# Top-2 experts of a two-block image network: products on image pairs in plain fp32, and routing weights spread through DRAM

**Profile.** How to read it: one execution, slowest core, us unless ns; L and a number is a source line. 1 busy time by engine, 2 the same in 40 slices (tenths; PEclk the granted TensorE clock), 3 DMA queues, 4 the chain that set the end, 5 groups by cost and what they waited for, 6 DMA issues and landing times.

```text
span 404.5 us, 7796 instructions
## 1 busy us (share of the span) xinstructions
PE 346.0 (86%) x2889; PEld 215.8 (53%) x2889; DVE 266.4 (66%) x782; ACT 176.2 (44%) x325; POOL 162.0 (40%) x165
## 2 busy tenths in 40 slices
PE   0177788996479999999999999999776999999995
PEld 0167787975354655655655545566453444444442
DVE  6978436458769787687785885996624455565563
ACT  1154324321154554555555644445523445545441
POOL 7965145024746745634320033699910800000000
PEclk9999669757569999999999999999969999999999
DMA  6320000000000000000000000000000000000001
GB/s 214 92 54 2 1 1 2 2 0 0 1 2 0 2 1 2 1 1 2 2 0 1 2 1 3 2 2 2 0 2 0 2 28 28 28 27 27 7 24 52
DMA packets 10345, 6.21 MB, mean 15 GB/s; under 512 B 6104, under 2 KB 10244, under 8 KB 10308
## 3 DMA queue, kind: packets, MB, share of 16 engines
q1 hardware_dynamic: 10308, 5.71, 4.8%
HBM read 3.61 MB, written 2.10 MB: 14 GB/s over the span
## 4 chain that ended last, share of the span: by engine, by line
PE 48%; POOL 24%; issue 14%; DVE 10%; ACT 3%; POOLq 0%; DVEq 0%; ACTq 0%
PE pair L1717 7%; PE pair L1730 7%; PE pair L1705 7%; PE pair L1613 4%; POOL ln_rstd L583 3%; POOL rstd L534 3%; PE pair L1571 3%; PE pair L1419 3%; PE pair L1553 3%; PE pair L1409 3%; POOL hl L559 3%; POOL x L560 2%; POOL rstd L461 2%; POOL xn L522 2%; POOL x L524 2%
## 5 line engine op out<-in xcount | busy, mean ns | idle before, releaser
L1101 DVE SCALAR_TENSOR_TENSOR hid<-pair,neg_shift,YZ 128x512 f32<-128x512 f32 x64 | 45.1, 747 | 39.2 <-PE pair L1717 39.2
L817 DVE TENSOR_TENSOR scaled<-act,pair 128x512 f32<-128x512 f32 x64 | 43.5, 682 | 26.9 <-PE pair L1571 22.6
L1245 ACT ACTIVATE act<-pair,cols 128x512 f32<-128x512 f32 x64 | 43.9, 686 | 36.1 <-PE pair L1553 34.9
L1340 ACT ACTIVATE hid<-pair,bn 128x1024 f32<-128x1024 f32 x32 | 38.5, 1205 | 43.1 <-PE pair L1705 42.9
L1553 PE MATMUL pair<-xs,w1s 128*128 128x512 f32 x128 | 46.6, 446 | 0.0
L583 POOL TENSOR_TENSOR ln_rstd<-ln_var,neg_half 128x8 f32<-128x8 f32 x16 | 26.4, 1658 | 43.5 <-DVE ln_var L837 43.5
L1571 PE MATMUL pair<-scaled,w 128*64 128x256 f32 x256 | 40.7, 398 | 0.0
L1730 PE MATMUL pair<-hid,fo 64*64 64x256 f32 x512 | 33.9, 380 | 0.6 <-DVE hid L1101 0.6
L1705 PE MATMUL pair<-xs_ffn,f1f 64*64 64x512 f32 x256 | 34.4, 609 | 0.0
L1717 PE MATMUL pair<-hid,f 64*64 64x512 f32 x256 | 34.2, 604 | 0.0
L1613 PE MATMUL pair<-xp,vconv 64*64 64x256 f32 x512 | 32.4, 401 | 0.0
(11 more groups left out here) (225 smaller groups left out, 673.8 us busy)
## 6 DMA issues: line engine op xcount, KB each, us to landing
out_dram<-x SPq DMA_DIRECT2D x8, 256.0 KB, 2.5
x<-in_x_dram SPq DMA_DIRECT2D x3, 512.0 KB, 5.9
x<-in_x_dram SPq DMA_DIRECT2D x2, 256.0 KB, 2.9
w1f<-in_L_ffn_w_dram SPq DMA_DIRECT2D x2, 128.0 KB
f1f<-in_L_ffn_W_dram SPq DMA_DIRECT2D x2, 128.0 KB
fo<-in_L_ffn_Wo_dram SPq DMA_DIRECT2D x2, 128.0 KB
w<-in_L_ffn_w_dram SPq DMA_DIRECT2D x2, 64.0 KB
wd<-in_L_conv_Wd_dram SPq DMA_DIRECT2D x2, 64.0 KB, 2.3
```

Of the source, the lines that this page charges most:

```text
L817: v.tensor_tensor(scaled[:, n % 2, :], act[:, n % 2, :], bank[2 + n % 2][:, :], ALU.mult).then_inc(hidden_scaled, 1)
L1101: v.scalar_tensor_tensor(out=hid2[:, n % 2, u, :].rearrange("p (j n) -> p j n", j=2), in0=h, scalar=neg_shift2[:, k, u:u + 1], in1=w, op0= ...
L1245: s.activation(act[:, n % 2, :], bank[n % 2][:, :], ACT.Gelu, bias=cols[:, n % KP:n % KP + 1]).then_inc(hidden_gelu, 1)
L1340: s.activation(hid1[:, n % 2, :, :], pair_of("layer1", n)[:, :, :], ACT.Relu, scale=bn1[:, 0, k:k + 1], bias=bn1[:, 1, k:k + 1]).then_inc( ...
```

**Timings so far.**

| what | us |
|---|---|
| median of three runs (401.69 to 406.32) | 406.21 |
| the profiled execution's own time | 406.31 |
| its span, first to last instruction | 404.5 |
| PE busy / DVE / ACT / POOL in the span | 346.0 / 266.4 / 176.2 / 162.0 |
| mean granted TensorE clock | 0.924 of full |

**Reference program.**

```
logits = t @ router_w.T                       # 8 experts
probs = softmax(logits)
rw, re = top_k(probs, 2); rw = rw / rw.sum()
out = t
for e in range(8):
    h = gelu(t @ w1[e] + b1[e])               # 64 -> 64
    out = out + combine[:, e] * (h @ w2[e] + b2[e])
```

**Change tried.**

- Layout: `moe_mult` writes the normed tokens in the order (token group, image), so `moe_x` transposes 4 tiles instead of 8, with no high and low half: rows 0 to 63 are the channels of one image, 64 to 127 those of the other. `hi`, `moe_low`'s subtraction, `w1s` and its preparation go.
- `moe_first` makes, for a pair of experts and the whole block, eight fp32 products 64x64 on 256 columns; `moe_second` makes the same number of the same shape, and `moe_bias` eight of 64x64 on 128 columns per block.
- `gelu` writes its result over its input in PSUM, two ACTIVATE of 128x512 for each of four k.
- The combine weights: one transpose of 128x64 per block (`moe_c`), `c_copy` to `cT` (64x128), a DMA of it to DRAM (`c_dram`), a wait of SyncE for that, and then eight DMAs that each write 64 partitions x 4 KB (the same 4 KB read 64 times) into `spread[b % 2]`, two buffers that lie on `xs_ffn` and on `hid1`/`hid2`. `moe_scale` waits for its own pair of them (`c_spread[k]`), and multiplies 128x1024 from PSUM by SBUF, four times per block.
- Routing reads the logits from PSUM, in 16 steps; `route(b + 2)` is in block b instead of `route(b + 1)`, part 0 (14 instructions, `moe_stat` between them) behind `moe_scale(b, 2)`, part 1 (2) behind `moe_scale(b, 3)`. Two blocks are routed ahead of the loop.
- One `moe_add` (128x512) per block, one `back` of four transposes.

```diff
             for b in range(NB):
+                sp.wait_ge(c_copied, b + 1)
+                sp.dma_start(c_dram.ap()[b].rearrange("h e (r n) -> (h e r) n", r=T), cT[:, b % 2, :]).then_inc(c_written, 16)
+                sp.wait_ge(c_written, 16 * (b + 1))
+                for k in range(KP):
+                    wait(sp, hidden_scaled, KP * (b - 2) + k + 1)
+                    wait(sp, c_spread[k], 32 * b)
+                    for th in range(2):
+                        sp.dma_start(spread[b % 2][halves(th), 2 * k:2 * k + 2, :, :].rearrange("p e i n -> p (e i n)"),
+                                     rep(c_dram.ap()[b, th, 2 * k:2 * k + 2].rearrange("(a e) n -> a (e n)", a=1), 0, C)).then_inc(c_spread[k], 16)
...
+            def moe_scale(b, k):
+                N = KP * b + k
+                dve.wait_ge(c_spread[k], 32 * (b + 1))
+                dve.wait_ge(hidden_gelu, 2 * N + 2)
                 wait(dve, second_done, N - 1)
-                v.tensor_tensor(scaled[:, n % 2, :], act[:, n % 2, :], bank[2 + n % 2][:, :], ALU.mult).then_inc(hidden_scaled, 1)
+                v.tensor_tensor(scaled[:, N % 2].rearrange("p u i n -> p i u n"),
+                                pair[N % 2][:, :, :].rearrange("p i (u n) -> p i u n", u=2),
+                                spread[b % 2][:, 2 * k:2 * k + 2, :, :].rearrange("p u i n -> p i u n"), ALU.mult).then_inc(hidden_scaled, 1)
...
-            for part in range(5):
-                route(0, part)
+            route(0, 0)
+            route(0, 1)
             moe_stats(2)
...
+            route(1, 0)
+            route(1, 1)
+            moe_stats(3)
+            for b in range(NB - 1):
                 moe_scale(b, 0)
                 moe_scale(b, 1)
                 if b == NB - 2:
                     ln_start(0, 0)
+                moe_scale(b, 2)
+                if b:
+                    moe_add(b - 1)
+                if b + 2 < NB:
+                    route(b + 2, 0, b + 4)
+                if b + 4 < NB:
+                    moe_aggr(b + 4)
+                moe_scale(b, 3)
+                if b + 2 < NB:
+                    route(b + 2, 1)
...
+            def moe_c(b):
+                pe.wait_ge(route_step, 16 * (b + 1))
+                t.transpose(bank[7][0:T2 * E, P:2 * P], cw[:, :], ident[:, :]).then_inc(c_T, 1)
+
+            def moe_first(b, k):
+
+                N = KP * b + k
+                wait(pe, hidden_scaled, N - 1)
+                if k == 0:
+                    pe.wait_ge(tok_T_copied, b + 1)
+                for u in range(2):
+                    e = 2 * k + u
+                    for i in range(2):
+                        for th in range(2):
+                            last = t.matmul(pair[N % 2][halves(th), i, 2 * P * u:2 * P * (u + 1)], w1f[halves(i), C * e:C * (e + 1)],
+                                            xs[halves(i), b % 3, 2 * P * th:2 * P * (th + 1)], start=True, stop=True)
+                last.then_inc(hidden_done, 1)
...
             for b in range(NB):
+                if b:
+                    moe_first(b, 0)
+                    moe_second(b - 1, 2)
+                if b + 2 < NB:
+                    moe_x(b + 2)
+                if b + 1 < NB:
+                    moe_c(b + 1)
+                if b:
+                    moe_first(b, 1)
+                    moe_second(b - 1, 3)
+                moe_first(b, 2)
+                moe_second(b, 0)
+                if b:
+                    moe_back(b - 1)
+                if b + 2 < NB:
+                    moe_logits(b + 2)
+                moe_first(b, 3)
+                moe_second(b, 1)
...
             for b in range(NB):
                 gelu(b, 0)
+                if b == 0:
+                    tanh(1)
+                if b + 2 < NB:
+                    evac_x(b + 2)
+                if b + 1 < NB:
+                    c_copy(b + 1)
+                if b == NB - 1:
+                    ln_square(0, 0)
                 gelu(b, 1)
+                if b:
+                    evac_y(b - 1)
                 gelu(b, 2)
```

More of the change, by code:

```diff
@@ L272, in metaformer_kernel @@
         route_tanh = S("route_tanh")
[L273 to L276, removed]
+        c_T = S("c_T")
+        bias_in = S("bias_in")
+        c_copied = S("c_copied")
+        c_written = S("c_written")
+        c_spread = [S(f"c_spread{k}") for k in range(KP)]
         hidden_done = S("hidden_done")
@@ L805, in moe_add, with step @@
[L805 to L815 removed]
+                def step(n, after):
+                    dve.wait_ge(route_step, base + after)
@@ L1243, in gelu @@
+            def gelu(b, k):
+                N = KP * b + k
                 act_e.wait_ge(hidden_done, N + 1)
-                wait(act_e, hidden_scaled, N - 1)
-                s.activation(act[:, n % 2, :], bank[n % 2][:, :], ACT.Gelu, bias=cols[:, n % KP:n % KP + 1]).then_inc(hidden_gelu, 1)
+                for u in range(2):
+                    h = pair[N % 2][:, :, 2 * P * u:2 * P * (u + 1)]
+                    e = ROW_B1 + 2 * k + u
+                    s.activation(h, h, ACT.Gelu, bias=cols[:, e:e + 1]).then_inc(hidden_gelu, 1)
@@ new lines, in moe_bias @@
+            def moe_bias(b):
+                wait(pe, moe_y_copied, b)
+                pe.wait_ge(c_copied, b + 1)
+                for th in (1, 0):
+                    for u in range(2):
+                        for i in range(2):
+                            last = t.matmul(pair[2][halves(i), th, P * u:P * (u + 1)], b2m[:, 4 * th + 2 * i + u, :], cT[:, b % 2, :],
+                                            start=(u == 0), stop=False)
+                    if th:
+                        last.then_inc(bias_in, 1)
@@ new lines, in moe_second @@
+            def moe_second(b, k):
+                N = KP * b + k
+                if k == 0:
+                    moe_bias(b)
+                pe.wait_ge(hidden_scaled, N + 1)
+                for u in range(2):
+                    for th in range(2):
+                        if k == 0 and u == 0 and th:
+                            pe.wait_ge(bias_in, b + 1)
+                        for i in range(2):
+                            last = t.matmul(pair[2][halves(i), th, 0:2 * P], w2[halves(th), 2 * k + u, :], scaled[halves(th), N % 2, u, i, :],
+                                            start=False, stop=(k == KP - 1 and u == 1))
+                last.then_inc(second_done, 1)
```

475 lines of the change are left out of this document (182 added, 293 removed).

**Estimate beforehand.** PE bound the expert stage (16.0 us a block); a DVE-PE circle would give 12.3. 122.5 + 73.8 + 19.5 + 2.5 = 218.3 to the convolution instead of 243.95; 406.3 - 25.6 + 0.4 = 381, stated 382, range 371 to 404.

**Effect.** New time over old: 0.9586, so faster.

The changed kernel takes 388.26 us (median of four runs, 386.26 to 389.2) against 406.26 of the kernel before on the same chip (401.69 to 407.82). The ratio is 0.9586, with a 95% interval of 0.9496 to 0.9677: 4.1% faster. Forecast were 382.0 in a range of 371 to 404. The profiled execution took 386.26, 5 more than the sum of 381 that was made against the profiled execution of before.

The account below looks back on a forecast made before the run.

Parts of the forecast that it names:

- the 9.7 of the sum: PE's work in one block of the new expert loop, summed part by part: 9.7 us against 15.9 before.
- The circle of DVE and PE: Expert loop: dependent chain through scales, gelus, products and route sets the block at 12.3 us instead of 16.0.
- gelu 2 ends at 4.9, scale 2 at 6.2: Chain of one block, counted in us from the end of scale 3: `moe_scale(b, 2)` follows its gelu directly.
- the 73.8 for six equal blocks: Expert loop: the six blocks that contain a route take 12.3 us each, 73.8 us together.
- the signs that the prediction named for being wrong: DVE waits for spread DMAs; route steps of 0.8 to 1.1 us beside POOL; loop clock under 0.9; first scale behind 126.
- It is just clear: Loop: POOL's 7.7 us of work ends at 6.3, before route part 0 at 7.1, so no collision is charged.
- the 122.5: Start of the expert loop: time in us of the new first scale, between 119 and 126; the old was at 119.3.
- Rival 2: POOL's operations collide with route steps in the loop, 0.85 us per step, 394 to 406 us; chance 0.15.
- The 9.3 + 3.5 = 12.8: Spread DMAs per block without overlap: 9.3 us for bytes at 225 GB/s, 3.5 for write landing and first bytes.
- Rival 1: Spread DMAs set the block: at 131 GB/s 19.5 us a block, 443 us in all; chance 0.13.
- Rival 4: PE, with idle stretches, is granted only 1.2 GHz: 19 us a block, 430 us in all; chance 0.04.
- Rival 3: Block circle is shorter by interleaving, bound by DVE's or PE's sum: 10.5 us a block, 371 us; chance 0.10.

Follow-up runs that it names:

- Run 5: Changed kernel plus products nobody reads filling PE's idle places, 34 around the first two routes and 8 ahead of each later `moe_c`: 384.33 us, ratio 0.9447.
- run 6: Changed kernel with POOL's residual of pair 1 held until part 0 of the second route, `route(1)`, is through: 385.75 us, ratio 0.9496.
- run 8: Changed kernel with `moe_c` after `moe_first(b, 1)`, PE filler products, and POOL's residual of pair 1 held for the second route: 384.37 us, ratio 0.9492.
- run 9: Changed kernel with PE fillers and POOL held twice, for part 0 of the second and of the third route; `moe_c` order unchanged: 383.21 us, ratio 0.9496.
- run 7: Changed kernel with POOL's x and residual in the loop waiting for the logits of pair b+2, so they run beside the route: 397.63 us, ratio 0.9804.
- run 3: Changed kernel with part 0 of the route cut to one subtraction for blocks 2 and up, statistics kept, combine weights older values: 378.22 us, ratio 0.9321.
- run 1: Changed kernel with each spread DMA moving 16 instead of 1024 values per partition for blocks 2 to 7: 387.58 us, ratio 0.9551.

**Why the prediction was right.**

**PE.** A set was put at 0.87 and is 0.87 (150.90 to 151.76) to 0.91; the bias at 0.85 and takes 153.88 - 152.95 = 0.93, transposes back 0.5, the logits 0.9. PE is busy 10.6 in a block against the 9.7 of the sum, so this term was 0.9 too small: the sets where the kind of work changes take 0.91 to 0.97, the transposes of the tokens with their tail 0.65 (147.01 on) instead of 0.4, bias and transposes back 0.1 more each. Its idle place at the end of a block is 2.1 us, where about 2.5 were forecast. That a set of four-quadrant products keeps the rate of the feed-forward stage is borne out.

**The circle of DVE and PE** was right in place and order, with one term too small. From the end of scale 3 (149.26), forecast and measured: the route's last step 0.55 and 0.44, scale 0 ends 1.8 and 1.6, scale 1 4.4 and 4.4, scale 2 6.2 and 7.1, the add 6.8 and 7.7, part 0 begins at 7.1 and 7.6, aggregate ends 10.9 and 11.7, scale 3 12.2 and 12.8. The step that failed is "gelu 2 ends at 4.9, scale 2 at 6.2": the gelu did end at 4.9, the scale not at 6.2 but at 7.1. `moe_scale(b, 2)` has a second condition, that the buffer of `scaled` has been read by `moe_second(b, 0)`; those products stand behind the bias, which waits for y to be copied. The row at 155.09 shows it: 1.39 idle, ended by L1550. 0.9 too little, of which 0.4 came back, as the logits were done by then and part 0 followed the add at once. So four blocks (two of 12.8, and two of 12.3, which have no aggregate any more) came within some 0.5 of the 12.3.

**What was not in the sum.** From the start of the loop to the convolution, 122.5 to 218.3 was forecast and 123.09 to 222.68 measured: the first scale +0.6, the six routed blocks 79.7 instead of 73.8 (+5.9), the last two and the tail 19.9 instead of 22.0 (-2.1). The +5.9 are: first block +3.1, two blocks +0.5 each, the slow one +1.8. Run 5 puts the clock's share at 0.9 + 1.2. For the rest of the first block, runs 6, 8, 9 show POOL on the route there. So the 73.8 for six equal blocks is the term that was sized most wrongly; the 2.1 too many for the end of the loop hid a third of it, and no run was aimed at that end. Behind the convolution 1.2 more, which I had carried over as nothing; no run was aimed at it either. Of the signs that the prediction named for being wrong, two came: a granted clock under 0.9 in the loop, in these two blocks, and route steps of 0.9 us and more beside POOL, ahead of the loop and in its first block.

**POOL beside DVE.** "It is just clear" was right for the blocks in the middle, where part 0 takes 3.5 us, and wrong ahead of them: `route(1)` lost 3.2 us to four collisions, where the forecast had charged nothing beyond the 3.6 of any route. In the total it hardly shows, and that was luck: with POOL held off (run 6) the first scale comes at 120.77, so the 122.5 was some 1.7 too late without collisions, and with them, at 123.09, it looks right. Rival 2 was thus right on the price of a step (0.85; measured 0.65 to 0.92) and half right on place; with collisions forced into the loop, run 7 reached its 394 to 406 (397.63), about half of it by the clock. The rule of the Trainium skill ("SBUF — State Buffer", "Who interferes with whom") that the shared port pair is an exclusive lock agrees with the rows shown at run 6: a waiting step ends about 0.1 us behind POOL's instruction. The power is an exception in this case: the route's step at 149.18 took its 0.26 us while a power on POOL (L542, 1.67 us from 148.57) was under way.

**DMA.** Put at 225 GB/s of full share, measured 240; the whole at 158 to 172 a block and a share of 0.66 to 0.71, where "170 GB/s, under 0.8" was written. The 9.3 + 3.5 = 12.8 of the prediction for a block without overlap was near, but by its parts it is 8.8 for the bytes and 1.8 for the write; that the first bytes take 1 more no run shows by itself, and run 3 has 11.9 for the whole. Rival 1 was wrong since its 131 GB/s was a rate at a share of 0.58, for other transfers. The 103 GB/s of the Trainium skill ("DMA: Bandwidth & Descriptors", "Latency and other measured facts") was measured there for copies between tensors with a row pitch of 4 MiB and more; it did not come for 64 partitions that read the same 4 KB, at 240.

**Clock.** Rival 4 had 430 for a loop at 1.2 GHz all along. Of it came a small part: 0.88 in one block and 0.50 from about 115 to 128. It lay not far off: in run 7, with PE idle 2.2 to 3.4 us ahead of the blocks, the clock fell to 0.87 to 0.91 in each of four, though no run came near 19 us a block by it. The prediction had read 0.50 in the stretch before, but its sum took PE's full rate from the first block on.

**The other rivals.** Rival 3 (371) had the circle at 10.5 if it interleaved; run 3 shows that only without the route a block is that short. POOL was as summed, 7.7; ACT had 6.4 where about 7 was said.

**What to carry to other kernels.**

When a circle of two engines sets the pace, write down for each instruction in it all of its conditions, the buffer it writes as well as the data it reads; the one left out here was the only wait of the circle that was wrong. The start of a loop is not like its other blocks: the clock, the neighbours on POOL and the depth of the pipeline are different there, and it deserves a sum of its own. A stall removed next to a shared resource can move (the two holds of POOL pushed the same collisions one route further, then into its second part), so ask of each delay where the delayed work lands. And what is removed from the circle in the middle of a loop may be owed at its end (run 3), so measure to the next stage.

**What the runs showed of the hardware.**

DMAs that fill 64 partitions from one 4 KB piece of DRAM run at 239 to 240 GB/s at a share of 1.02 to 1.03, in the loop 5.2 to 5.7 us from issue to landing. The first block's small write is not the usual 1.8 us: the one issued at 122.29 was through only shortly before the next spreads at 126.00, 3.7 us, behind the spreads of the block before; in run 3 these writes take 5.0 us in the median and up to 6.9. After an idle stretch of 2.07 us PE came back once at 1.2 GHz for the next sets, and in the same place of the same block in runs 1 and 6 (14.04 and 14.12 us), while equal stretches before other blocks left it at 2.4; in run 7 it fell behind stretches of 2.2 to 3.4 us before four blocks. A small delay can thus cost twice, once itself and once by the clock (run 7: 1.3 and 1.3 us).
